# The order of the four score products of a key tile in a cross-attention kernel

## The edit

Before, each half of the query columns got both of its products, then the other half got its own. After, both halves get the product with `kcat`, then both get the product with `khs`. The waits for the two exponentials now stand ahead of the first and the second product; the wait for the row of maxima in `Q2` stands ahead of the third. The operands, the sums and the banks are as before.

```diff
-                for half in range(2):
-                    cols = slice(half * 512, half * 512 + 512)
+                halves = [(half, slice(half * 512, half * 512 + 512)) for half in range(2)]
+                for half, cols in halves:
                     if n:
                         pe.wait_ge(s_exp, 2 * n - 1 + half)
                     else:
                         evacuated(pe, user[half])
                     mm(ps[0:m, half, :], kcat[:, b % 2, kt * P:kt * P + m], Q1[:, g % 2, cols], start=True, stop=False)
-                    if kt == 0 and half == 0:
-                        pe.wait_ge(s_mq, 16 * (g + 1))
+                if kt == 0:
+                    pe.wait_ge(s_mq, 16 * (g + 1))
+                for half, cols in halves:
                     mm(ps[0:m, half, :], khs[:, b % 2, kt * P:kt * P + m], Q2[:, g % 2, cols],
                        start=False, stop=True).then_inc(s_sc, 1)
```

## The program it belongs to

```python
kv_rope = kv_c * cos[None] + _rotate_half(kv_c) * sin[None]
q_r = jnp.einsum('bshq,hqr->bhsr', q_big, W_qr)
k_r = jnp.einsum('bld,hdr->bhlr', kv_rope, W_kr)
scores = jnp.einsum('bhsr,bhlr->bhsl', q_r, k_r)
attn = jax.nn.softmax(scores, axis=-1)
ctx_c = jnp.einsum('bhsl,bld->bhsd', attn, kv_rope)
```

## Baseline

| | before |
|---|---|
| time, median of 3 runs | 875.26 us (875.01 to 883.25) |
| profiled execution, its own time | 875.13 us |
| its span | 873.3 us |
| TensorE matmul busy | 798.6 us (91%) |
| VectorE, ScalarE, GpSimd busy | 493.7, 385.2, 428.6 us |
| mean granted TensorE clock | 0.968 of full speed |
| chain that ended last: TensorE, ScalarE | 82%, 4% |
| products of line 418, 421 | 416 each, 187.8 and 166.0 us busy |
| exponentials of line 850 | 416, 225.5 us busy |

### One profiled run, no edit

The page is one execution under the profiler, slowest core; times in us unless marked ns, Lnnn a source line. Parts: engine busy times, 40 slices in busy tenths (PEclk is TensorE's granted clock), DMA queues, the critical chain, the costliest instruction groups (busy, mean ns, idle before and its releaser), DMA issues.

```text
span 873.3 us, 10196 instructions
## 1 busy us (share of the span) xinstructions
PE 798.6 (91%) x3588; PEld 440.0 (50%) x3588; DVE 493.7 (57%) x698; ACT 385.2 (44%) x753; POOL 428.6 (49%) x218
## 2 busy tenths in 40 slices
PE   5999897999999999999999999999799998649992
PEld 3688443444445444444544444454344366527771
DVE  4247764766765677676567767646775244202223
ACT  2334434555452556545255554525354544114441
POOL 5100039657548474664767557555566810433331
PEclk9999998999999999999999999999899999969996
DMA  9420370000000000000000000000000060143315
GB/s 297 117 98 1 139 295 0 1 1 1 1 20 1 1 1 1 1 0 20 1 30 1 1 1 1 1 1 1 0 1 1 0 265 1 52 137 104 104 50 174
DMA packets 14626, 41.95 MB, mean 48 GB/s; under 512 B 2384, under 2 KB 8912, under 8 KB 14256
## 3 DMA queue, kind: packets, MB, share of 16 engines
q1 hardware_dynamic: 12320, 35.12, 11.9%
q0 software_dynamic: 2256, 6.18, 1.9%
HBM read 34.00 MB, written 11.32 MB: 52 GB/s over the span
## 4 chain that ended last, share of the span: by engine, by line
PE 82%; DVE 5%; ACT 4%; POOL 3%; issue 3%; DMA 2%; SPq 0%; ACTq 0%; POOLq 0%; DVEq 0%
PE ps L433 21%; PE ps L418 14%; PE ps L421 10%; PE ps L463 8%; PE ps L783 4%; PE ps L449 3%; PE ps L601 3%; PE ps L804 3%; ACT big L850 2%; DVE mxp L1182 2%; PE ps L509 2%; POOL sorted_x L1118 2%; PE ps L477 2%; PE ps L680 1%; POOL big L1070 1%
## 5 line engine op out<-in xcount | busy, mean ns | idle before, releaser
L850 ACT ACTIVATE big<-ps 128x512 f32<-128x512 f32 (+1 forms) x416 | 225.5, 593 | 260.0 <-PE ps L421 248.8
L1182 DVE TENSOR_REDUCE mxp<-ps 128x1 f32<-128x804 f32 x256 | 246.1, 991 | 100.4 <-PE ps L465 100.2
L1070 POOL TENSOR_TENSOR big<-big 128x1024 f32<-128x1024 f32 x96 | 252.0, 2625 | 76.3 <-ACT big L850 70.5
L433 PE MATMUL ps<-big,kvn 128*64 128x512 f32 (+1 forms) x832 | 203.0, 606 | 0.0
L418 PE MATMUL ps<-arr 128*128 128x512 f32 (+1 forms) x416 | 187.8, 451 | 12.1 <-ACT big L850 12.1
L421 PE MATMUL ps<-arr 128*128 128x512 f32 (+1 forms) x416 | 166.0, 399 | 0.2 <-DMA arr<-mrow 0.2
L1066 POOL TENSOR_TENSOR big<-big 128x1024 f32<-128x1024 f32 x16 | 38.1, 2384 | 208.3 <-ACT big L850 208.3
L418 PEld LDWEIGHTS ps<-arr 128*128 128x128 f32 (+1 forms) x416 | 77.0, 185 | 88.1 <-ACT big L850 48.0
L463 PE MATMUL ps<-arr 64*128 64x402 f32 x256 | 96.2, 421 | 10.8 <-DVE mxp L1182 9.0
L463 PEld LDWEIGHTS ps<-arr 64*128 64x128 f32 x256 | 42.2, 186 | 116.3 <-issue 78.0
L433 PEld LDWEIGHTS ps<-big,kvn 128*64 128x64 f32 (+1 forms) x832 | 49.8, 136 | 95.4 <-issue 78.9
(11 more groups left out here) (161 smaller groups left out, 809.2 us busy)
## 6 DMA issues: line engine op xcount, KB each, us to landing
wgu_sb<-in_wgu SPq DMA_DIRECT2D x1, 5632.0 KB, 16.7
big<-in_wdn SPq DMA_DIRECT2D x1, 4096.0 KB, 12.7
sorted_x<-in_blank SPq DMA_DIRECT2D x1, 3999.0 KB, 25.0
big<-sorted_x SPq DMA_DIRECT2D x31, 129.0 KB, 2.3
big<-in_wq SPq DMA_DIRECT2D x4, 512.0 KB, 18.2
big<-in_wo SPq DMA_DIRECT2D x4, 512.0 KB, 5.3
big<-placed_y SPq DMA_DIRECT2D x8, 256.0 KB, 4.7
kraw<-in_ctxk SPq DMA_DIRECT2D x4, 416.0 KB, 6.3
```

The costliest lines, as they stand in the source:

```text
L433: last = mm(ps[64 * r:64 * r + 64, 2, :], kvn[0:m, (g // UNITS) % 2, kt, :], probs[0:m, n % 4, r * 512:r * 512 + 512], start=kt == 0, stop ...
L850: acts(probs[0:m, n % 4, half * 512:half * 512 + 512], ps[0:m, half, :], ACT.Exp).then_inc(s_exp, 1)
L1070: nc.gpsimd.tensor_tensor(accP, accP, probs[:, n % 4, :], ALU.add).then_inc(s_addP, 1)
L1182: V.reduce_max(mxp[:, t, half:half + 1], ps[:, 4 + 2 * half:6 + 2 * half, 0:CW], AX.XY).then_inc(s_mrd, 1)
```

## Expected

TensorE was taken to set the pace in the cross-attention, with little to spare against the exponentials. Losses of 21 and 9 us on 875 us gave 905 us, taken a little lower: 902 us, range 888 to 914 us (8 in 10).

## On the chip

The kernel now needs 2.8% more time.

The changed kernel took 900.68 us (median of 6 runs, 899.0 to 902.52), and the kernel before, in runs beside it, 875.69 us. The ratio is 1.0278, 95% interval 1.024 to 1.0316: it is slower by some 25 us. Little else moved: there are as many products, loads and transfers, the mean clock is nearly the same (0.971 against 0.968), and TensorE has 82% of the chain that ended last in both. Of the ratios in this document one, that of the first experiment, leaves out an execution as slow, 893.24 us at a mean clock of 0.960, and it is this execution that was profiled.

A forecast was written before the change was run, and what follows sets the result against it.

The forecast's parts named there:

- An odd and the next even tile lose 0.3 us together: Cross-attention, odd to even tile with other products between: the fourth product starts at 406.93 instead of 406.63 us.
- the slack of 0.31 us: Before the change, the exponentials end at 406.08 and the third product starts at 406.39 us: 0.31 us to spare.
- the two moves of one step: The exponentials start one step later, 0.24 us; the second half's exponential is wanted by the second product, one step earlier.
- 0.14 us from the exponentials' end to the start of the product that waits: Taken from the last group, 688.34 to 688.48: puts the second product at 406.46 after the exponentials end at 406.32.
- With nothing between the tiles both moves count in full, 0.45 us: Tile 11 to 12 in 16 groups and five pairs of the last group lose 0.45 us each: 9 us.
- Some 70 tight pairs, 21 us: Odd to even tiles, five in each of 15 groups, less those with transposes between: some 70 places, 21 us.
- In the other intervals nothing is lost: Intervals between score tiles where several products lie between: no loss.
- Nothing pays the loss back, as TensorE's other work is its own: Cross-attention: TensorE's other work gives back none of the lost time.
- The idle time of 12.1 us before the first product grows to some 40 us: TensorE's idle time at the first score product grows from 12.1 to some 40 us, so 875 + 30 = 905 us.
- The strongest way to the other side: the repeated operand is not loaded again: Score products: each of 416 repeats sheds 0.02 us and the waits stay hidden, giving 867 us; no separate chance given.

The follow-up runs named there:

- the first experiment: Against the kernel before, old product order, only the first half told done to ScalarE by the third product instead of the second: 888.62 us, ratio 1.0113.
- the three experiments: Kernel before, old product order, with the first half told done late (888.62 us), the second exponential waited for early (886.46 us), or both (902.93 us).

## Afterwards

### Why the prediction was right

It was right in the direction, in the cause and, within 2 us, in the time: 902 us forecast, 900.68 us measured. That it came so near in the time was partly luck, as two terms of the loss in a tile and several places in the kernel made up for each other. The main cause is that the new order takes the slack between TensorE and ScalarE's exponentials from both ends at once: the exponentials of a key tile start one product later (0.23 us), and the second of them is wanted one product earlier. With these two waits moved, and the products left in their old order, the kernel took 902.93 us, 1.0302 times the time before, and the changed kernel 1.0278 times. In a plain group (one with no transposes and no projection between its tiles) both take 36.98 us where the kernel before takes 35.02 us.

*An odd and the next even tile lose 0.3 us together.* The sum was right: 0.30 us in a plain group. Of its terms the slack of 0.31 us and the two moves of one step hold. The third, 0.14 us from the exponentials' end to the start of the product that waits, was misread. In the last group of the kernel before, the exponentials ended at 688.34; these rows follow:

```profile
688.25 0.40 PE L421 MATMUL ps<-arr 128*128 128x512 f32 x1
688.39 0.19 PEld L418 LDWEIGHTS ps<-arr 128*128 128x128 f32 x1 [0.19 <-ACT big L850]
```

The load started 0.05 us behind the end, and its product, at 688.48, came one ordinary step of 0.23 us behind the product before it. In the changed kernel the load that was held started 0.06 us behind the end (415.97 to 416.03), and the next product 0.34 us after it (416.37) where the prediction had a step of 0.235 us. One term was some 0.08 us too long and the other some 0.1 us too short. Either move by itself stayed almost within the slack and cost 0.06 us in such a pair, so the two together cost more than twice their sum.

*With nothing between the tiles both moves count in full, 0.45 us.* Right: 0.46 us from tile 11 over tile 12 to the next group. Each move alone cost 0.24 and 0.21 us there; without slack they simply add.

*Some 70 tight pairs, 21 us.* Too many. Counted in the trace of the changed kernel, 62 pairs lost this much, 58 of them in groups 1 to 14 and four in group 0: in the groups that prepare the next keys or project the context, the transposes and projections widen one or two of the five intervals (2.08 us from tile 5 to 6 instead of 1.70), and the pair loses 0.02 us. At 0.30 us they make 18.5 us, and the 19 places without slack (one in each of groups 1 to 14, five in the last) 8.9 us.

*In the other intervals nothing is lost.* Right where it could be read: 2.52 us from tile 0 to 1 in both kernels. *Nothing pays the loss back, as TensorE's other work is its own.* This step failed. Some of that work waits for VectorE. From tile 7 to 8 in group 4 the second pair of raw maxima waited for VectorE's reduction of an earlier one, first in the kernel before, then in the changed one:

```profile
272.24 0.44 PE L463 MATMUL ps<-arr 64*128 64x402 f32 x1 [0.68 <-DVE mxp L1182]
```

```profile
276.23 0.45 PE L464 MATMUL ps<-arr 64*128 64x402 f32 x1 [0.28 <-DVE mxp L1183]
```

TensorE came later and idled 0.4 us less; the interval got shorter by 0.4 us, here and in group 8 (2.64 to 2.24 and 2.25 us), and with both waits moved in the old order likewise. Group 0, where TensorE waited up to 3.5 us for an exponential that itself waited for GpSimd's additions, was 2.3 us shorter than before (41.15 against 43.47 us). What moved group 0 was not isolated: with both waits moved in the old order it took 43.24 us, so the 2.3 us are no steady effect of the waits. Over the cross-attention, from the first to the last load of line 418, the time grew from 596.3 us (101.1 to 697.4) to 620.7 us (101.3 to 722.0), by 24.4 us. The tight pairs and the places without slack alone make 27.4 us.

*The idle time of 12.1 us before the first product grows to some 40 us.* This step failed as it was put. That row shows 15.0 us. The time is there, but as 22.8 us more of matmul busy time, since the modelled ends run over short waits. The loss was near the forecast (30 us in the sum, 25 us measured), the row in which it would be seen was not. The weight loads' wait for the exponential grew too, from 48.0 to 75.2 us, but it was already 70.2 us with the first half told done late and nothing else changed, where a plain group lost 0.55 us and not 1.96 us, so it is no measure of the loss either.

*The strongest way to the other side: the repeated operand is not loaded again.* It did not happen. The page has 3588 loads in both kernels, those of the score products with means of 185 to 187 ns, and where no wait intervenes the step from product to product stayed 0.23 us. The Trainium skill, on the page "TensorE: Matmul & The Clock Gate", section "Step-by-step: what each phase is for", has it that TensorE pulls a weight load ahead of products in flight, if the load goes to the background weight buffer or to other rows of the array. The trace agrees where nothing is waited for: with the first half told late, a product starts at 420.70, the load of the next at 420.81, and the product it belongs to at 421.04. This suggests that a load saved would have saved no time, but no run left a load out. Behind a wait the load is held too: with both waits moved and the old order, load and second product both start at 425.74, and the step to the next is 0.34 us instead of 0.23 us, as it is from 420.70 to 421.04, where the first product's own load had waited.

### What to carry to other kernels

Where one engine fills a buffer in two halves and another empties them, as here, finish each half as early and ask for each buffer as late as the work allows: interleaving the halves, which puts the products with the same operand side by side, cost a step at both ends and saved nothing. Slack is a sum: two small shifts that are each nearly free can together cost more than twice their sum, so compare the end of the awaited work with the start of what waits for it, place by place, before either is moved. On a busy TensorE measure from start to start: its busy time hides short waits, and the idle time of its weight loads also counts waits that delay no product. And ask what else the engine waits for, as a later arrival shortens that wait.

### What the runs showed of the hardware

In the profiled runs of the three experiments the first score product started at 109.0 to 109.2 us, against 101.1 and 101.3 us in the kernel before and the changed one, though nothing ahead of it had been changed. The stretch from 60 to 101 us shows why. First the kernel before, then the one with both waits moved (busy time of each engine, granted clock, DMA):

```profile
60.00:101.00 41.00, 36.69 (x260) 28.88 (x259) 30.02 (x64) 15.50 (x33) 0.00 (x0) 1.00 0.00 1
```

```profile
60.00:101.00 41.00, 39.08 (x233) 32.07 (x231) 23.85 (x56) 14.54 (x33) 0.00 (x0) 0.79 0.01 4
```

The granted clock was 0.79 on the mean there, so TensorE was for a part of it at the lower of its two levels (1.2 and 2.4 GHz). Ahead of it, from 20 to 60 us, the engine was busy for 39.9 of 40 us in both kernels at full clock; why it fell in one and not in the other is not shown. The timed runs of one kernel differ along with their mean clock: with the first half told done late, 877.94 us at 0.973 and 893.24 us at 0.960. The latter run's profile has another low stretch in group 1, from 160 to 180 us (clock 0.83), but the clock is not all that made this group long (42.14 us against 36.28 us before): TensorE first waited for GpSimd.

```profile
160.98 1.97 PE L480 MATMUL ps<-big,ones 128*64 128x512 f32 x4 [2.33 <-POOL big L1079]
```

The intervals of group 7 lie clear of these stretches. In the changed kernel and in the one with both waits moved they agree to 0.01 us, so they settle differences that the total times leave wide: with the first half told done late the ratio has an interval of 1.0044 to 1.0181, while group 7 took 35.57 us against 35.02 us before.
